# States' product with C moved to GpSimd, input of the scan moved to PSUM, loop over chunks written out

### What is the reference?

```python
def step(h, inp):
    d_t, B_t, C_t, x_t = inp
    dA = jnp.exp(d_t[..., None] * A)
    h = dA * h + (d_t * x_t)[..., None] * B_t[:, None, :]
    y = jnp.einsum('ben,bn->be', h, C_t)
    return (h, y)
...
for e in range(N_EXPERTS):
    w_e = jnp.where(sel == e, top_w, 0.0).sum(axis=-1)
    ye = jax.nn.silu(hs @ Wg[e]) * (hs @ Wu[e]) @ Wd[e]
    out = out + w_e[:, None] * ye
```

### What does the change do?

- The product with C moves from VectorE to GpSimd. Its rows of C no longer come from TensorE: the 16 rows are stored to DRAM once for each chunk, and one DMA for every two states loads two rows, broadcast to 128 partitions.
- `u` becomes one PSUM bank (the bank that held the spread C), written and scanned half by half: product, scan, product, scan.
- The copy of the last column goes to ScalarE.
- The tiles of the experts are put into another order: turn ahead of gate, up in the unit of the gate and after it, the down product two units after the gate instead of four, its copy one unit later.
- The loop over four middle chunks is written out; two one-element products on GpSimd and one small operation in the routing go.

```diff
 def run_pipeline(eng, iteration):
-    for i in (-1, 0, 1, 2):
-        iteration(Step(i))
-    with eng.Fori(0, 2, 1) as j:
-        iteration(Step(3, j))
-        iteration(Step(4, j))
-    for i in range(7, NC + 3):
+    for i in range(-1, NC + 3):
         iteration(Step(i))
...
                              h[:, :, :, :].rearrange("p a b t -> p (a b t)")[:, 0:NT * D]
                              .rearrange("p (i d) -> p i d", i=NT)).then_inc(cleared, 16)
+            def store_c(s):
+                sp.wait_ge(misc_taken, s.misc("A_BC") + 1)
+                wait(sp, hc_ready, s.count("A", NS, -2))
+                sp.dma_start(c_dram[s.parity("A")].rearrange("m (n t) -> (m n) t", t=T),
+                             bc_full[NS:2 * NS, :]).then_inc(c_stored, 16)
+            def load_c(s, stage, m):
+                if m == 0:
+                    sp.wait_ge(c_stored, s.count(stage, 16, 16))
+                else:
+                    wait(sp, hc_ready, s.count(stage, NS, 2 * m - 2))
+                sp.dma_start(c_rows[:, m % 2, :],
+                             c_dram[s.parity(stage)][m:m + 1, :].to_broadcast([P, 2 * T])).then_inc(c_loaded[m % 2], 16)
             def iteration(s):
                 for k in range(UNITS):
                     if s.has("A") and s.i0 >= 0 and k == WHEN["A_load"]:
                         load_x(s)
+                    if s.has("A") and k == WHEN["C_store"]:
+                        store_c(s)
+                    if s.has("A") and k == WHEN["C_rows"]:
+                        load_c(s, "A", 0)
+                    if s.has("B") and k % 4 == 1 and k < UNITS - 3:
+                        load_c(s, "B", k // 4 + 1)
                     if s.has("F") and k == WHEN["F_norm"] + 1:
                         sp.wait_ge(y_out_ready, s.count("F", NJ, NJ))
                         sp.dma_start(chunk_rows(out, s, "F"), y_out[:, :, :]).then_inc(stored, 16)
...
                         pool.tensor_tensor(out=dx[q][:, :, :], in0=delta[q][:, :, :], in1=act_x[:, :, :],
                                            op=ALU.mult).then_inc(dx_ready, 1)
+            def multiply_c(s, n):
+                m = n // 2
+                pool.wait_ge(scanned, s.count("B", NS * NH, (n + 1) * NH))
+                if n % 2 == 0:
+                    pool.wait_ge(c_loaded[m % 2], s.count("B", 16 * NS // 4, 16 * (m // 2 + 1)))
+                wait(pool, added, s.count("B", NS, n - 1))
+                pool.tensor_tensor(out=hc[:, n % 2, :, :], in0=h[:, n % 2, :, :],
+                                   in1=c_rows[:, m % 2, n % 2 * T:(n % 2 + 1) * T].unsqueeze(1).to_broadcast([P, NH, T]),
+                                   op=ALU.mult).then_inc(hc_ready, 1)
             pool.wait_ge(mamba_weights, 16 * N_MAMBA)
             run_pipeline(pool, iteration)
...
                     act.wait_ge(x_turned, s.count(stage, NT, i + 1))
                     act.activation(xsT[:, i % 2, :], xy_bank[:, 0:P], ACT.Copy).then_inc(xT_taken, 1)
+            def keep_carry(s, stage, n):
+                q = s.parity(stage)
+                act.wait_ge(scanned, s.count(stage, NS * NH, (n + 1) * NH))
+                act.activation(carry[q][:, n, :], h[:, n % 2, :, T - 1], ACT.Copy).then_inc(carried, 1)
...
                     last = pe.transpose(misc_tok[:, j, :], src[:, j, :], ident[:, :])
                 last.then_inc(misc_filled, 1)
-            def spread(s, stage, n, row, dst, filled):
-                pe.matmul(dst[:, :], pick[:, row:row + 1].to_broadcast([3 * 2 * NS, P]), bc[s.parity(stage)][:, :],
-                          start=True, stop=True).then_inc(filled, 1)
             def spread_b(s, stage, n):
                 if n == 0:
                     pe.wait_ge(bc_ready, s.count(stage, 5, 5))
                 wait(pe, u_ready, s.count(stage, NS * NH, n * NH))
-                spread(s, stage, n, n, b_bank, b_filled)
-            def spread_c(s, stage, n):
-                wait(pe, hc_ready, s.count(stage, NS, n))
-                spread(s, stage, n, NS + n, c_bank, c_filled)
+                pe.matmul(b_bank[:, :], pick[:, n:n + 1].to_broadcast([3 * 2 * NS, P]), bc[s.parity(stage)][:, :],
+                          start=True, stop=True).then_inc(b_filled, 1)
             def expert_of(s, stage, i, known):
...
                     pe.wait_ge(tile_loaded[i % NB], s.count(stage, 16 * NT // NB, 16 * (i // NB + 1)))
                     wait(pe, xT_taken, s.count(stage, NT, i))
-                    wait(pe, y_taken, s.count(stage, NT, i - 2 if i > 2 else min(i - 1, 0)))
+                    wait(pe, y_taken, s.count(stage, NT, max(i - 1, 0)))
                     pe.transpose(xy_bank[:, 0:P], xs[:, i % NB, :], ident[:, :]).then_inc(x_turned, 1)
                     expert_of(s, stage, i, known)
-                i = tile_at(g, 1)
+                i = tile_at(g, 2)
                 if i is not None:
-                    wait(pe, turn_taken, s.count(stage, NT, i))
-                    e = expert_of(s, stage, i, known)
-                    pe.matmul(up_bank[:, :], xsT[:, i % 2, :], w_up[:, bass.ds(e, 1), :], start=True,
-                              stop=True).then_inc(up_filled, 1)
+                    pe.wait_ge(hid_ready, s.count(stage, NT, i + 1))
+                    for f in range(NQ):
+                        last = pe.transpose(turn_bank[:, f * P:(f + 1) * P], hid[:, i % 2, f * P:(f + 1) * P], ident[:, :])
+                    last.then_inc(turned, 1)
                 i = tile_at(g, 0)
                 if i is not None:
                     e = expert_of(s, stage, i, known)
...
                               stop=True).then_inc(gate_filled, 1)
             def tile_second(s, stage, g, known):
+                i = tile_at(g, 0)
+                if i is not None:
+                    wait(pe, turn_taken, s.count(stage, NT, i))
+                    e = expert_of(s, stage, i, known)
+                    pe.matmul(up_bank[:, :], xsT[:, i % 2, :], w_up[:, bass.ds(e, 1), :], start=True,
+                              stop=True).then_inc(up_filled, 1)
                 i = tile_at(g, 2)
-                if i is not None:
-                    pe.wait_ge(hid_ready, s.count(stage, NT, i + 1))
-                    for f in range(NQ):
-                        last = pe.transpose(turn_bank[:, f * P:(f + 1) * P], hid[:, i % 2, f * P:(f + 1) * P], ident[:, :])
-                    last.then_inc(turned, 1)
-            def tile_third(s, stage, g, known):
-                i = tile_at(g, 4)
                 if i is not None:
                     e = expert_of(s, stage, i, known)
                     pe.wait_ge(turn_taken, s.count(stage, NT, i + 1))
-                    wait(pe, y_taken, s.count(stage, NT, i))
-                    if i == NT - 1 and s.has("D"):
-                        pe.wait_ge(xT_taken, s.count(stage, NT, NT + 1))
-                    else:
-                        pe.wait_ge(xT_taken, s.count(stage, NT, min(i + 3, NT)))
+                    pe.wait_ge(xT_taken, s.count(stage, NT, min(i + 2, NT)))
                     for f in range(NQ):
                         last = pe.matmul(xy_bank[:, 0:D], hidT[:, i % 2, f, :], w_down[:, bass.ds(e, 1), f, :],
                                          start=(f == 0), stop=(f == NQ - 1))
...
                         if s.has(stage):
                             tile_first(s, stage, g, known)
                     if s.has("B"):
-                        if k % 2 == 0:
-                            spread_c(s, "B", k // 2)
-                        elif k < UNITS - 1:
+                        if k % 2 == 1 and k < UNITS - 1:
                             spread_b(s, "B", (k + 1) // 2)
                     if s.has("A") and k == UNITS - 1:
                         spread_b(s, "A", 0)
                     for stage, g in (("tail", k + UNITS), ("D", k)):
                         if s.has(stage):
                             tile_second(s, stage, g, known)
-                            tile_third(s, stage, g, known)
-                    if s.has("C") and k == WHEN["C_last"]:
+                    if s.has("C") and k == WHEN["C_last"] + 1:
                         add_state(s, "C", NS - 1)
-                    if s.has("B") and k == WHEN["B_init"]:
-                        start_states(s)
-                    if s.has("B") and k % 2 == 0 and k > 0:
-                        add_state(s, "B", k // 2 - 1)
                     if s.has("C"):
                         q = s.parity("C")
                         if k == MISC["C_out"]:
...
                         dve.wait_ge(cleared, 16 * 2)
                 dve.wait_ge(b_filled, s.count("B", NS, n + 1))
                 for half in range(NH):
-                    dve.tensor_tensor(out=u[:, half, :], in0=dx[q][:, half, :], in1=b_bank[:, :],
+                    wait(dve, scanned, s.count("B", NS * NH, n * NH + half))
+                    dve.tensor_tensor(out=u_bank[:, :], in0=dx[q][:, half, :], in1=b_bank[:, :],
```

(85 more changed lines are left out.)

### What did one profiled run look like?

The page is one execution under the profiler, slowest core; times in us unless marked ns, Lnnn a source line. Parts: engine busy times, 40 slices in busy tenths (PEclk is TensorE's granted clock), DMA queues, the critical chain, the costliest instruction groups (busy, mean ns, idle before and its releaser), DMA issues. The chain is left out here.

```text
span 1235.9 us, 14416 instructions
## 1 busy us (share of the span) xinstructions
PE 986.8 (80%) x3560; PEld 486.2 (39%) x3560; DVE 977.2 (79%) x1574; ACT 579.1 (47%) x1167; POOL 320.7 (26%) x337
## 2 busy tenths in 40 slices
PE   3576566988897998899878988898979988878715
PEld 0122132345443543454434444444445444444411
DVE  3399989989999899979996999889997995433210
ACT  3524523645563755556553656365546443533301
POOL 1110023003341135214340425122521341331041
PEclk9988787999999999899889999899989998999955
DMA  8200000000110011000110101001100110110010
GB/s 250 59 1 1 0 8 29 9 18 27 30 35 18 26 31 37 20 26 28 29 32 15 31 26 44 13 27 31 44 18 14 34 46 20 33 54 24 17 31 8
DMA packets 58035, 38.31 MB, mean 31 GB/s; under 512 B 9569, under 2 KB 52674, under 8 KB 57954
## 3 DMA queue, kind: packets, MB, share of 16 engines
q1 hardware_dynamic: 53858, 28.95, 8.3%
q0 software_dynamic: 4096, 8.40, 2.4%
HBM read 21.20 MB, written 16.12 MB: 30 GB/s over the span
## 5 line engine op out<-in xcount | busy, mean ns | idle before, releaser
L986 DVE TENSOR_TENSOR_SCAN h<-decay,carry,u 128x512 f32<-128x512 f32 x256 | 345.6, 1390 | 0.0
L823 PE MATMUL bank<-hc,ident 128*128 128x512 f32 x512 | 264.7, 643 | 0.0
L785 PE MATMUL bank<-w_gate,xsT 128*128 x240 | 139.9, 667 | 55.9 <-DVE th_gate L1007 45.6
L552 ACT ACTIVATE decay<-delta,a_neg 128x512 f32<-128x512 f32 x256 | 170.1, 713 | 25.9 <-DVE h L986 23.4
L975 DVE TENSOR_TENSOR u<-dx,bank 128x512 f32<-128x512 f32 x256 | 163.1, 677 | 11.2 <-PE bank L737 6.5
L1018 DVE TENSOR_TENSOR hid<-th_gate,bank 128x512 f32<-128x512 f32 x120 | 81.8, 682 | 108.4 <-PE bank L775 108.3
L737 PE MATMUL bank<-bc,pick 96*128 96x512 bf16 x256 | 103.9, 407 | 69.0 <-DVE hc L997 57.9
L997 DVE TENSOR_TENSOR hc<-h,bank 128x1024 f32<-128x1024 f32 x128 | 155.1, 1212 | 0.6
L808 PE MATMUL bank<-w_down,hidT 128*128 x960 | 137.0, 289 | 1.6 <-issue 1.6
L775 PE MATMUL bank<-w_up,xsT 128*128 x240 | 127.2, 612 | 8.4 <-issue 7.3
L577 ACT ACTIVATE th_gate<-bank 128x512 f32<-128x512 f32 x120 | 71.0, 592 | 134.0 <-PE bank L785 133.6
(11 more groups left out here) (162 smaller groups left out, 1179.9 us busy)
## 6 DMA issues: line engine op xcount, KB each, us to landing
xs<-xs_dram SPq DMA_DIRECT2D x120, 64.0 KB, 1.9
ys_dram<-ys SPq DMA_DIRECT2D x120, 64.0 KB, 1.5
x_in<-in_L_attn_hidden_states SPq DMA_DIRECT2D x8, 256.0 KB, 3.0
w_gate<-in_L_attn_Wg SPq DMA_DIRECT2D x1, 2048.0 KB, 9.3
w_up<-in_L_attn_Wu SPq DMA_DIRECT2D x1, 2048.0 KB, 14.3
out<-y_out SPq DMA_DIRECT2D x8, 256.0 KB, 2.4
xs_dram<-h SPq DMA_DIRECT2D x2, 960.0 KB, 6.7
xs_dram<-hn,slot POOLq DMA_INDIRECT x64, 2.2
```

The costliest lines, as they stand in the source:

```text
L552: act.activation(decay[:, n % ND, half, :], delta[q][:, half, :], ACT.Exp, scale=a_neg[:, half, n:n + 1]).then_inc(decay_ready, 1)
L785: pe.matmul(g_bank[:, :], xsT[:, i % 2, :], w_gate[:, bass.ds(e, 1), :], start=True, stop=True).then_inc(gate_filled, 1)
L823: last = pe.matmul(state_bank[half][:, :], ident[:, :], hc[:, n % 2, half, :], start=False, stop=(n == NS - 1))
L986: dve.tensor_tensor_scan(out=h[:, n % 2, half, :], data0=decay[:, n % ND, half, :], data1=u[:, half, :], initial=carry[q][:, n, half:half ...
```

### How long did it take before?

| what | value |
|---|---|
| median of 3 runs (lowest, highest) | 1239.42 us (1239.06, 1243.48) |
| the profiled execution: time, span | 1237.64 us, 1235.9 us |
| busy over the span: PE, DVE, ACT, POOL | 80%, 79%, 47%, 26% |
| mean granted clock of TensorE | 0.921 |
| scan, L986: 256 instructions | 345.6 us, mean 1390 ns |
| product for u, L975: 256 instructions | 163.1 us, mean 677 ns |
| product with C, L997: 128 instructions | 155.1 us, mean 1212 ns |
| spreading of B and C, L737: 256 instructions | 103.9 us, mean 407 ns |
| adding up of states, L823: 512 instructions | 264.7 us, mean 643 ns |
| products of 128x1024 on GpSimd, L518 and L523: 8 each | mean 2754 and 2361 ns |

### Faster or slower?

New time over old: 1.0367, so slower.

| what | before | after |
|---|---|---|
| median (lowest, highest), 4 runs each | 1239.53 us (1239.06, 1243.48) | 1287.28 us (1280.35, 1288.84) |
| ratio of the times, 95% interval | | 1.0367 (1.0323 to 1.0412) |
| the profiled execution: time, span | 1237.64, 1235.9 us | 1280.35, 1278.6 us |
| busy time, page: PE, DVE, ACT, POOL | 986.8, 977.2, 579.1, 320.7 us | 978.2, 931.0, 593.9, 583.1 us |
| first and last start of a scan | 54.6, 1028.0 us | 50.2, 1064.8 us |

What follows compares the result with a forecast made beforehand. It took VectorE as the bound before and TensorE after: about 112 us a chunk plus 4 us of waits, 116 us, 17 less; eight chunks give 136 us, so 1239 becomes about 1105 us, range 1060 to 1175 us.

Steps and rivals of the forecast that it cites:

- The change takes 23 us a chunk from VectorE: Product with C, 58.2 us, and copy, 11.5 us, leave VectorE; over three chunks that is 23 us a chunk.
- VectorE sets the pace before: Steady stretch of the kernel before: VectorE busy for 366.7 of 400 us, TensorE for 353.7, so VectorE sets the pace.
- The scan with its second operand in PSUM is not disturbed by GpSimd: Scan on VectorE: with its second operand in PSUM it keeps its undisturbed 1.23 us while GpSimd runs.
- The way to a slower kernel that the prediction named: Scan stands still under GpSimd, 1.14 us or more per product; VectorE needs 137 us a chunk, time about 1275 us.
- GpSimd can bear the product: GpSimd's load: 16 products of 2.37 us add 38 us to its 42 us a chunk, below 116.
- What this saves stays off the path: What the scan saves by keeping its undisturbed 1.23 us under GpSimd was expected not to shorten the path; no size given.
- The tiles' new order has no term in the sum: Tiles of the experts: the forecast time included no gain or loss for their new order.
- TensorE becomes the bound, with 4 us of waits a chunk, and 136 us are gained: Steady chunks: TensorE's 112 us plus 4 us of waits make 116 us, 17 us less; eight chunks give 136 us.

### Why was the prediction wrong?

The prediction was 1105 us, 134 us faster; the kernel took 1287, 48 us slower. The main cause is that GpSimd's product, while it reads SBUF, holds up many other operations of VectorE: 76 to 91 us, which alone cancels the 71 us that the move of the product gained. The new order of the tiles, 43 us, then makes the kernel slower. With the order alone taken back the kernel took 1244.3 us, level with before; with the product alone cut small or replaced by memsets it took 1196 to 1198 us, faster than before. The prediction's steps:

- **The change takes 23 us a chunk from VectorE: right. VectorE sets the pace before: not borne out.** The recurrence and the two products of a tile fell from 853.0 to 669.0 us of VectorE time, 184.0 us, or 23 us for each of eight chunks. But less work for VectorE was not less time: with the tiles' old order and all else changed it was busy for 918.5 us, 58.7 less than before, and the kernel took as long. In the kernel before the two engines waited for each other: VectorE 108.3 us for the up product, TensorE 45.6 us for VectorE's silu.
- **The scan with its second operand in PSUM is not disturbed by GpSimd: right.** All 256 scans took 1278 to 1282 ns; before, 1246 to 3308. The way to a slower kernel that the prediction named, a scan that stands still, did not happen; that its 1275 us lies near the measured time is luck.
- **GpSimd can bear the product: right as to its load.** It was busy for 583 of 1279 us. With memsets of 2.26 us a state in place of the product of 2.43 us the kernel took 1197.8 us.
- **"What this saves stays off the path", with GpSimd's cost looked for in the scan alone: wrong, 76 to 91 us, and the main cause.** VectorE has other operations that read two tiles of SBUF: the taps of the convolution, `act_x`, `delta`, the combination of the experts, the weights of the routing. Hardly one ran into GpSimd before (`act_x` took 658 to 692 ns in all 16 instances), and in nearly every chunk some do after; their like, with some casts and copies, grew by 95.6 us in all (`act_x` 677 to 1778 ns, the 128x8 product of the weights 167 to 1731 ns). With the product with C cut to 8 of 512 columns a half the kernel took 1196.1 us, 91.2 us less; with the memsets, which read nothing, it took 89.5 us less, and the 128x8 product was back at 167 ns. TensorE, which in both kernels adds up zeros, all or nearly all, was busy for 24 and 21 us less; whether the zeros have a part in that was not tested. The Trainium skill, page "SBUF — State Buffer", section "Who interferes with whom", has this rule: "A DVE instruction with two SBUF inputs contends with a GpSimd instruction that reads SBUF", and not with one that only writes it; both halves agree with the 1731 ns under the product and the 167 ns under the memsets. The prediction looked for the hold-up at one instruction and had to look at every instruction of the engine.
- **The tiles' new order has no term in the sum: wrong, 43 us.** With the tiles alone put back the changed kernel took 1244.3 us, 0.4% above before; the new order alone, in the kernel of before, took 1294.8 us, 54.4 us more. In the new order the turn (the transposes of `hid`) is TensorE's first work in a unit and waits for `hid`: it waited 43.0 us in all, and 1.6 with the tiles put back. Most of that wait only moved, as gate and up waited 0.2 and 0.8 us, and 37.4 and 36.0 with the tiles put back. VectorE in turn waited 53.5 us for the row of B, which TensorE issues behind the tile, and 2.8 us with the tiles put back. Over the whole span TensorE was idle for 24 us more and busy for 15 us more than with the tiles put back. That the order costs is shown; which link of the loop costs is not: with the row of B issued ahead of the transpose the time fell by only 7.1 us, hardly beyond the spread of the runs.
- **TensorE becomes the bound, with 4 us of waits a chunk, and 136 us are gained: too much, by 63 us even without the two costs.** The 4 us had no row behind them: TensorE waited 15 us a chunk before, and 22 us of a chunk's 139 in the changed kernel. With the tiles put back and the product made small the kernel took 1168.0 us, 71 us below before. TensorE was then the busiest engine, 362 of 400 us, but idle for 38, about 12 us a chunk.

The account, by medians: 1239 us, less 71 for VectorE's relief, plus 76 for GpSimd's product (1168.0 to 1244.3, measured with the product made small; memsets were not run in the old order), plus 43 for the order (1244.3 to 1287.3). The sizes depend on each other: the order costs 54 us alone and 28 with the product made small. The parts of the change that were not run alone (the copy of the carry on ScalarE, the written-out loop, the DMA loads) are inside the 71.

### What carries over to other kernels?

Before work goes to GpSimd, list every operation of VectorE that reads two SBUF tiles, not the largest alone, and price each as if it met a GpSimd product: for their length, small operations lose most (here 167 to 1731 ns). When a diff also reorders another loop, give the new order its own term: ask, for each engine's first instruction in a unit, which engine it waits for, and whether that engine in turn waits for it. Run the reordering by itself: here it would have shown a loss of 4.6% in one run.

### What did the runs show of the hardware that was not expected?

An operation of VectorE of 128x8 elements with both operands in SBUF, 167 ns alone, took 1950 to 1957 ns in seven of its eight instances of the changed kernel, 1731 ns on average, so the loss goes by GpSimd's instruction and not by VectorE's. In the timeline of that kernel a one-operand reduction just ahead of it ran at full speed (0.22 us) under the same GpSimd product, and the 128x8 operation ended with the product:

```profile
585.04 2.34 POOL L547 TENSOR_TENSOR hc<-h,c_rows 128x1024 f32<-128x1024 f32 x1 [2.07 <-DVE h L1005]
...
585.19 0.22 DVE L1091 TENSOR_REDUCE chosen_w<-chosen 128x8 f32<-128x64 f32 x1
...
585.45 1.95 DVE L1094 TENSOR_TENSOR weight<-chosen_w,rdenom 128x8 f32<-128x8 f32 x1
```

The product started at 585.04 and ended at 587.38 us, the 128x8 operation at 587.40.

GpSimd's product is held up in its turn when VectorE's operation started first. Of the 128 products with C the shortest took 2338 ns and the median one 2358, but the two that started just behind a VectorE operation of 128x4096, which reads one large tile, took 4380 and 4362 ns. The first of them:

```profile
113.17 2.33 DVE L1242 TENSOR_SCALAR w_gate<-w_gate,w_rms 128x4096 f32<-128x4096 f32 x1
...
113.33 4.38 POOL L547 TENSOR_TENSOR hc<-h,c_rows 128x1024 f32<-128x1024 f32 x1 [4.72 <-DVE h L1005]
```
